# One dependent chain of 64-element VectorE operations in two chains of 32 elements: the second half's FFN neuron scan

## What was changed

With `h == B` the list of columns has two entries, so each half step of the second half becomes two operations of 2 columns (32 elements), each of which waits for its own predecessor only. The first half's list (its segment length is LONG as well) stays one entry of four columns.

```diff
@@ def ffn_segments(h, seg):
-                columns = ((0, 2, 2), (2, FCH, FCH)) if seg == SHORT else ((0, FCH, FCH),)
+                columns = ((0, 2, 2), (2, FCH, FCH)) if h == B else ((0, FCH, FCH),)
                 return segments(ffn, h, seg, columns, of_half[h].f_filled)
```

## The computation

```python
x = x + attn_a(layernorm(x)); x = x + moe(layernorm(x))     # linear attention; 8 experts, top 2
x = x + attn_b(layernorm(x)); x = x + moe(layernorm(x))     # attn_b: spiking RWKV block

def lif_step(v, x_t):                  # leaky neuron, reset at a spike
    v = v + (x_t - v) * 0.5
    s = (v - 1.0 >= 0)
    return v * (1.0 - s), s

# in attn_b, for each batch row (T steps, D = 128, F = 512):
...
x1 = layernorm(residual + attn_out, ln1_g, ln1_b)
s1 = lif_scan(x1 @ W1.T + b1)          # 512 channels, one step after the other in time
ffn_out = lif_scan(s1 @ W2.T + b2)
return layernorm(x1 + ffn_out, ln2_g, ln2_b)
```

## The kernel as it stood

| | before |
|---|---|
| time, median of 3 | 186.15 us (185.93 to 201.15) |
| profiled execution's time | 185.97 us |
| its span, slowest core | 184.2 us (cores 183.2 to 184.2) |
| TensorE busy | 157.1 us (85%), of which 35.1 keeps warm (L334) |
| VectorE busy | 141.8 us (77%), 563 instructions |
| ScalarE / GpSimd busy | 69.7 us / 27.0 us |
| chain that ended last | TensorE 51%, VectorE 33%, issue 5%, ScalarE 5%, GpSimd 3% |
| VectorE busy in 110-116, 116-122, 122-128 us | 5.59, 5.69, 5.55 of 6 us |
| TensorE clock granted there | 0.72, 0.50, 0.93 of full speed |
| TensorE busy in 140-146, 146-152, 152-158 us | 6.00, 6.00, 6.00 of 6 us |

### Its profile

The page is one execution under the profiler, slowest core; times in us unless marked ns, Lnnn a source line. Parts: engine busy times, 40 slices in busy tenths (PEclk is TensorE's granted clock), DMA queues, the critical chain, the costliest instruction groups (busy, mean ns, idle before and its releaser), DMA issues.

```text
span 184.2 us, 3175 instructions; the slowest of 8 cores (183.2 to 184.2 us)
## 1 busy us (share of the span) xinstructions
PE 157.1 (85%) x1026; PEld 121.5 (66%) x1026; DVE 141.8 (77%) x563; ACT 69.7 (38%) x194; POOL 27.0 (15%) x59
## 2 busy tenths in 40 slices
PE   7989999999899997784079865599699999999993
PEld 2657589998899983443023433143589968899993
DVE  0788778667599887878999899999996796546663
ACT  3398334332666550617001072110234644444330
POOL 4204475801000003030000300003000002200000
PEclk9999999999999999999657997569999999999999
DMA  6799100000000000000000000000000000000000
GB/s 100 227 337 308 73 2 0 5 0 0 0 4 2 0 4 0 0 2 0 2 0 0 0 4 0 2 0 0 0 0 5 0 0 7 0 28 4 0 0 28
DMA packets 2817, 5.27 MB, mean 29 GB/s; under 512 B 368, under 2 KB 1648, under 8 KB 2672
## 3 DMA queue, kind: packets, MB, share of 16 engines
q1 hardware_dynamic: 2800, 5.06, 9.5%
HBM read 4.80 MB, written 0.26 MB: 27 GB/s over the span
## 4 chain that ended last, share of the span: by engine, by line
PE 51%; DVE 33%; issue 5%; ACT 5%; POOL 3%; POOLq 1%; DVEq 0%; ACTq 0%
PE down_bank L443 14%; DVE seg_v L1279 7%; DVE warm_u L1269 4%; PE up_a L322 3%; PE down_bank L334 3%; PE up_b L322 3%; PE up_b L323 3%; PE up_b L324 3%; PE up_a L323 3%; PE up_a L324 3%; DVE experts_f L1269 3%; PE side L466 3%; PE side L328 2%; DVE hidden L1200 2%; DVE experts_lo L1091 1%
## 5 line engine op out<-in xcount | busy, mean ns | idle before, releaser
L334 PE MATMUL down_bank<-warmer 128*128 128x512 bf16 x117 | 35.1, 447 | 9.5 <-DVE experts_f L1269 8.2
L443 PE MATMUL down_bank<-down_w,hidden 128*128 128x128 f32 x240 | 32.1, 276 | 1.0 <-DVE acc L1220 0.5
L443 PEld LDWEIGHTS down_bank<-down_w,hidden 128*128 128x128 f32 x240 | 29.4, 191 | 1.7 <-issue 1.6
L334 PEld LDWEIGHTS down_bank<-warmer 128*128 128x128 bf16 x117 | 12.4, 110 | 25.4 <-issue 9.2
L730 ACT ACTIVATE silu<-up_a 128x256 f32<-128x256 f32 x32 | 12.3, 385 | 23.9 <-PE up_a L324 19.0
L322 PE MATMUL up_a<-x_hi,experts_lo 128*128 128x256 f32 x56 | 18.9, 337 | 0.9 <-DVE hidden L1200 0.9
L1279 DVE SCALAR_TENSOR_TENSOR seg_v<-warm_u 128x64 f32<-128x64 f32 (+2 forms) x80 | 17.6, 223 | 1.3
L1200 DVE TENSOR_TENSOR hidden<-silu,up_a 128x256 f32<-128x256 f32 x32 | 13.3, 416 | 6.7 <-ACT silu L730 6.7
L322 PE MATMUL up_b<-x_hi,experts_lo 128*128 128x256 f32 x64 | 18.4, 288 | 0.0
L323 PE MATMUL up_b<-x_hi,experts_hi 128*128 128x256 f32 x64 | 18.0, 281 | 0.0
L324 PE MATMUL up_b<-x_lo,experts_hi 128*128 128x256 f32 x64 | 17.9, 280 | 0.0
(11 more groups left out here) (243 smaller groups left out, 297.2 us busy)
## 6 DMA issues: line engine op xcount, KB each, us to landing
experts_f<-in_experts SPq DMA_DIRECT2D x4, 512.0 KB, 10.1
down_w<-in_down SPq DMA_DIRECT2D x1, 1024.0 KB, 12.2
x_tok<-in_x SPq DMA_DIRECT2D x1, 256.0 KB, 3.6
attn_w<-in_attn_w SPq DMA_DIRECT2D x1, 256.0 KB, 5.9
rkvo_w<-in_rkvo SPq DMA_DIRECT2D x1, 256.0 KB, 11.4
lif_w<-in_lif_w SPq DMA_DIRECT2D x1, 256.0 KB, 11.7
lif_f<-in_lif_w SPq DMA_DIRECT2D x1, 256.0 KB, 12.3
out_x<-moe_out SPq DMA_DIRECT2D x2, 128.0 KB, 2.1
```

The lines of the kernel that those rows point to most:

```text
L334: mm(bank[:], warmer[:, 0:P], warmer[:], start=True, stop=True)
L443: last = mm(down_bank[:, at * C:(at + 1) * C], hidden[:, e % 2, c, j * P:(j + 1) * P], down_w[:, e, c], start=(c == 0), stop=(c == CHUNKS ...
```

## On the chip

Run time went up by 0.69%.

| | before | changed |
|---|---|---|
| time, median | 186.04 us (12 executions) | 187.25 us (12 executions) |
| ratio | | 1.0069, 95% interval 1.0057 to 1.0082 |
| profiled execution: span of the slowest core | 184.2 us | 185.5 us |
| profiled execution: median span of the eight cores | 183.85 us | 184.45 us |
| VectorE busy, instructions | 141.8 us, 563 | 144.1 us, 642 |

A second set beside the kernel before, on one chip, gave 187.13 against 185.99 us, ratio 1.0060 (1.0046 to 1.0075). The change makes the kernel about 1.2 us slower.

A forecast was written before the change was run, and what follows sets the result against it. The prediction took VectorE's chain of waits to bound the second half's share of the FFN scans, with TensorE only keeping warm. Its terms summed to +0.85 us over the kernel before, giving 187.0 us, range 186.1 to 188.4.

The forecast's parts named there:

- alternation: Where the second half's half steps take turns with the first half's: eight alternations, forecast to add 0.6 us.
- singles among the scans: Four single half steps among the four scans, forecast +0.3 us; two before them hide behind ScalarE's f_keep.
- the run behind them: The run of 9 half steps after the scans, forecast to save 0.2 us.
- output check and the long run behind it: Four singles in the output check, forecast +0.3 us, and the run of 12 behind it, -0.3 us.
- layernorms and split: Singles and runs of 2 to 6 around the layernorms and the split, forecast to change about 0.
- mixture A2: Three steps per gate product, forecast to break even, and two singles in the routing, +0.15 us.
- nothing behind it: After the last half step at 140.6 us, where TensorE sets the pace, no change was forecast.

## Review

### Why the prediction was right, and what it left out

**The main cause.** The change splits each half step of the second half's scan, a short VectorE operation of 64 elements that waits for the one before it, in two of 32. The kernel is slower by it (187.25 and 187.13 us against 186.04 and 185.99) because most of these half steps don't stand alone on VectorE. Where an independent operation fills the wait between two dependent ones, the second operation is pure cost (0.20 us for the pair where the whole one took 0.135); only where half steps stand in a long run does it fit into the wait and shorten the chain (a step every 0.227 us and not every 0.259). With the split kept only in runs of four or more the kernel took 185.75 us against 186.12 before, so it was faster; with the split everywhere but in those runs it took 188.13. One source of the cost stands out: left whole just where the second half's steps alternate with the first half's, the changed kernel took 186.51 us where the full change took 187.25 and 187.13.

**What one half step costs.** The prediction put a whole one at 0.26 us in a run and a pair at 0.225, and a pair between other work at 0.21 against 0.135. Its slope from 48 to 64 elements (0.24 and 0.26 us) gives 0.22 in these digits. The changed kernel has a pair every 0.227 us in its runs (124.35 - 122.08 = 2.27 us for ten on core 7 of its second profile), 0.20 us in the alternation, and 0.18 between two scans, where a whole one took 0.12. The prediction also weighed two other outcomes: singles cost only 0.03 us more, and the time falls to 185.5 us; or 32 elements take the 0.135 us of 64, no run gains, and the time rises by 3 us. Both fail: a single half step costs 0.06 to 0.07 us more, and the runs do gain. Halving the elements shortened an operation only from 0.22 to about 0.18 us. The Trainium skill, VectorE: DVE Perf Modes, § The TRN2 errata, says that many small tiles each pay a fixed latency that one large tile pays once; this trace agrees, as 32 elements take far more than half of what 64 take (0.18 against 0.22 us). The same page, § Rules for kernel authors, advises to count operations, not semaphores, in chains of them; in the long runs this trace differs, and the measurement decides: 64-element operations start every 0.259 us when each waits for the last and every 0.135 us when they alternate with another chain, and a run of pairs, with twice the operations, is 0.03 us a step shorter.

**The terms of the sum.** The forecast added up, stage by stage, what the pairs cost or gain. Forecast and measured on a typical core, in us: alternation +0.6, +0.53; singles among the scans +0.3, +0.24; the run behind them -0.2, -0.20; output check and the long run behind it 0, -0.04; layernorms and split 0, +0.08; mixture A2 +0.15, +0.13; nothing behind it, 0. Sum +0.85, measured +0.74. The alternation's term is a little too large because the pair takes 0.20 us and not 0.21. In the layernorms' term two runs of four gained nothing: ahead of the first normalised x3 GpSimd's reciprocal standard deviation ends last once VectorE is done earlier, so only the singles there are felt (4.47 to 4.65 us).

**The step that failed.** The prediction held that TensorE only keeps its clock up in this part of the kernel and so never holds VectorE up, and it had no term for how far the slowest core lies behind a typical one. The first holds for a typical core and not for every one. The time is that of the slowest core, and it rose by 1.2 us, not by 0.74. In the changed kernel a quarter of the core spans (35 of 144) lie at 185.2 us or above, 0.7 us over their median; before, 3% lie 0.6 us or more over theirs (15 of 448 at 184.5 us or above). That the forecast of 187.0 us still came within 0.25 us of the time is in part luck: it started from 186.15 us, where the larger set has 186.04, its sum was 0.1 us too large for a typical core, and it left out the 0.45 us between 0.74 and 1.2.

Two things were seen on the late cores. One is TensorE at 1.2 GHz: on a late core the granted clock was 0.50 in 124 to 126 us, right where TensorE does its products for the first half's tokens and three warming matmuls, which only keep the clock up (1.28 us), and VectorE's next statistics waited for them: 5.58 us for a stretch of 5.28. Just before that fall TensorE had two waits without a matmul, of 2.4 and 1.95 us, with nine warming matmuls between them. On the seven other cores of this execution the clock was full from 124 to 126 us. When all its waits were filled with warming matmuls the clock stayed full, this wait was gone from all eight cores and the late cores fell to 5 of 48, yet the time stayed at 187.36 us.

The other is a late start, and on the cores seen it is the larger. The three late cores of the changed kernel's two profiles (185.5, 185.3 and 185.3 us) were 1.1, 0.6 and 0.5 us behind the median core when they came to the second half's layernorm ahead of the scan, before any split half step; the latest had none of the TensorE wait (5.28 us), the two others 0.25 and 0.3 us of it. They were that late within the first 17 us. In the kernel before, and in it with the filled waits, no core of the profiled execution was more than 0.4 us behind the median one there. On the first two the attention weights had landed 6.7 and 6.3 us after issue, against 4.7 to 5.4 on the other cores; on the third they landed in 5.4 us like elsewhere. The change touches nothing there, and 80 more VectorE instructions in the kernel before didn't bring late cores about (1 of 80 core spans at 185.2 us or above). So of the 1.2 us, 0.74 are shown stage by stage; the remaining 0.45 are seen on the slowest core alone. A wait of 0.25 to 0.6 us at half the clock is one part on some cores, late starts are another, and why the changed kernel has more of these stays open.

### What to carry to other kernels

Splitting a short dependent operation in two pays only where nothing independent stands between its steps, and then by what the shorter operation saves of the wait (0.03 us a step here, from 64 to 32 elements); beside other work each split costs a second operation, 0.06 to 0.07 us here. So choose the form by the neighbours of each step, not for the whole chain: the same kernel was 0.4 us faster with the split only in its long runs and 2.0 us slower with it everywhere but there. And where the time is that of the slowest core, compare the spans of all cores over several executions, not one profile alone.

### What the runs showed of the hardware

- VectorE starts an independent operation of 64 elements 0.135 us after the last; a pair of 32 takes 0.20 us there and 0.18 us between two long operations, though each operation lasts about 0.2 us by itself: neighbours overlap.
- TensorE's granted clock fell to 0.50 (1.2 GHz) on different cores at different times of the same kernel, in a part where it had waits of 2 to 4 us without a matmul (3.8, 2.4 and 1.95 us on one core). 16 warming matmuls in the first of these waits only moved the fall to the later ones; with all three filled it stayed full on all eight cores from 106 to 136 us, and that alone bought no time: the kernel before went from 186.01 to 186.31 us.
